# A transformer layer of eight batches: LayerNorm's subtraction moved into the weights, its scale into the copies out of PSUM

**Trace summary.** One profiled execution on the slowest core, in us unless ns is written; L12 is line 12 of the kernel. 1 busy time (PEld: TensorE's weight loads), 2 busy tenths in 40 slices (PEclk: granted clock), 3 DMA queues, 4 the chain that ended last, 5 costly groups with the idle time before them and its releaser, 6 DMA issues.

```text
span 411.1 us, 8832 instructions
## 1 busy us (share of the span) xinstructions
PE 384.1 (93%) x3280; PEld 335.4 (82%) x3280; DVE 309.6 (75%) x639; ACT 181.0 (44%) x386; POOL 89.5 (22%) x137
## 2 busy tenths in 40 slices
PE   3288999999999999999999999999999999999995
PEld 1177788988799888988799788998789887998794
DVE  3648876789847996689939897489957898358993
ACT  2137565624535343544445345453446345352220
POOL 5810130005300341005300143004400013000331
PEclk9999999999999999999999999999999999999997
DMA  6600010001010010101010010100010000100002
GB/s 196 202 3 3 0 54 2 0 2 55 2 53 0 17 41 0 51 0 53 0 51 0 0 53 0 51 0 26 26 41 10 0 0 0 53 2 2 1 7 96
DMA packets 8260, 11.82 MB, mean 29 GB/s; under 512 B 1050, under 2 KB 6960, under 8 KB 8240
## 3 DMA queue, kind: packets, MB, share of 16 engines
q1 hardware_dynamic: 6288, 5.94, 4.3%
q0 software_dynamic: 1536, 4.33, 3.6%
q10 hardware_dynamic: 416, 1.28, 1.0%
HBM read 7.36 MB, written 4.19 MB: 28 GB/s over the span
## 4 chain that ended last, share of the span: by engine, by line
PE 89%; DVE 4%; POOL 3%; issue 1%; ACT 1%; DMA 1%; DVEq 0%; SPq 0%
PE ps L366 83%; PE ps L413 4%; DVE y L858 3%; POOL emb L298 2%; PE ps L392 2%; DMA idx_sb<-in_idx 1%; ACT k_group L660 1%; POOL k_group L330 0%; POOL q_group L330 0%; DVE y_lo L866 0%; DVE wqkv_lo L972 0%; ACT y_hi L660 0%; POOL ln_rstd L323 0%; DVE ln L845 0%; PE ps L397 0%
## 5 line engine op out<-in xcount | busy, mean ns | idle before, releaser
L929 DVE TENSOR_TENSOR wts<-ps,cst 128x512 f32<-128x512 f32 x128 | 82.0, 682 | 5.2 <-PE ps L366 5.1
L366 PE MATMUL ps<-wo_hi,at_hi 128*128 128x256 f32 x256 | 73.7, 288 | 0.0
L660 ACT ACTIVATE at_hi<-ps 128x512 fp32r<-128x512 f32 x64 | 38.2, 597 | 79.9 <-PE ps L366 79.2
L320 POOL TENSOR_TENSOR ln_ve<-ln_mv,cst 128x2 f32<-128x2 f32 (+1 forms) x33 | 7.3, 222 | 299.8 <-DVE ln_mv L850 299.8
L366 PE MATMUL ps<-wo_lo,at_hi 128*128 128x256 f32 x256 | 72.2, 282 | 0.0
L366 PE MATMUL ps<-wo_hi,at_lo 128*128 128x256 f32 x256 | 72.1, 282 | 0.0
L660 ACT ACTIVATE V<-ps 128x352 f32<-128x352 f32 (+1 forms) x96 | 43.2, 452 | 63.9 <-PE ps L366 63.8
L366 PE MATMUL ps<-wts,V 128*64 128x128 f32 x1024 | 70.0, 279 | 0.0
L366 PE MATMUL ps<-wqkv_hi,y_hi 128*128 128x352 f32 x192 | 67.2, 350 | 1.7 <-DVE y_lo L866 1.7
L366 PEld LDWEIGHTS ps<-wts,V 128*64 128x64 f32 x1024 | 54.6, 137 | 16.0 <-issue 13.4
L366 PE MATMUL ps<-wqkv_lo,y_hi 128*128 128x352 f32 x192 | 62.5, 326 | 0.0
(11 more groups left out here) (83 smaller groups left out, 594.5 us busy)
## 6 DMA issues: line engine op xcount, KB each, us to landing
out_h<-outb SPq DMA_DIRECT2D x7, 512.0 KB, 2.8
V<-in_wqkv ACTq DMA_DIRECT2D x1, 1056.0 KB, 5.0
outb<-in_wo SPq DMA_DIRECT2D x1, 1024.0 KB, 7.8
emb<-in_table,idx_cur POOLq DMA_INDIRECT x32, 2.8
raw_ff<-in_wff SPq DMA_DIRECT2D x1, 256.0 KB, 2.7
out_h<-outb SPq DMA_DIRECT2D x1, 256.0 KB, 2.1
out_h<-outb SPq DMA_DIRECT2D x2, 128.0 KB, 1.7
cst<-in_consts ACTq DMA_DIRECT2D x1, 198.5 KB, 2.7
```

The source lines that it names most:

```text
L320: nc.gpsimd.tensor_tensor(ln_ve[which][:, c], ln_mv[which][:, c, 1], cols[0], ALU.add).then_inc(s_ve[which], 1)
L366: return nc.tensor.matmul(*args, skip_group_check=True, **kw)
L660: return nc.scalar.activation(dst, src, ACT.Copy)
L929: tt(wts[:, c % 2, g * HG:(g + 1) * HG, :], ps[:, 5 + n % 2, :].rearrange("p (h t) -> p h t", t=P), causal.unsqueeze(1).to_broadcast([P, H ...
```

**Starting point.**

| what | value |
|---|---|
| time, median of three runs | 412.8 us |
| the profiled execution's span | 411.1 us |
| TensorE busy | 384.1 us (93%) |
| VectorE busy | 309.6 us (75%) |
| ScalarE busy | 181.0 us (44%) |
| GpSimd busy | 89.5 us (22%) |
| `norm_apply` (L858), 64 instructions | 36.6 us, 0.612 each |
| `add_ffn` (L955) of 128x512, 15 instructions | 10.3 us, 0.688 each |
| share of the chain that ended last: TensorE, VectorE, GpSimd | 89%, 4%, 3% |
| TensorE busy in the stretch 100 to 148 us | 47.32 of 48.00 us |

**Computes.**

```python
h = W[x] + 2 * (lora_A[:, x] through lora_B)         # embedding and its low-rank part
n = (h - mean(h)) / sqrt(var(h) + 1e-5)              # LayerNorm 1
q, k, V = n @ W_Q, n @ W_K, n @ W_V                  # q, k: one number for each head
q, k = tanh(q) * pi/4, tanh(k) * pi/4
heads = (cos q * cumsum(cos k * V) + sin q * cumsum(sin k * V)) / (the same with V = 1, + 1e-6)
h = h + heads @ W_O
n = (h - mean(h)) / sqrt(var(h) + 1e-5)              # LayerNorm 2
h = h + n @ (W + up_aux @ lora_up @ lora_down @ down_aux).T + b
```

**Patch.** The mean is subtracted from each column of W_QKV and of the feed-forward weight, once, on chip: TensorE makes the column sums with a matrix of ones (`w_sums`, `ff_sums`), VectorE subtracts 1/256 of them (`centre`, `centre_ff`). A product of raw rows with such a weight equals the product of mean-free rows with the old one. `turn_y` then turns the raw rows h1 and h2, `norm_apply` is gone, and rstd enters as the scale of ScalarE's copies of V and of its tanh, and in `add_ffn`, which is now one instruction for each tile of 128 tokens. VectorE's list at the start is in a new order, and a few waits guard rstd, which now is read later.

```diff
+            def w_sums():
+                pe.wait_ge(s_wqkv, 16)
+                for j in range(3):
+                    for k in range(KD):
+                        last = mm(ps[:, j, 0:THIRD], ones, raw_qkv[:, k, j * THIRD:(j + 1) * THIRD],
+                                  start=(k == 0), stop=(k == KD - 1))
+                last.then_inc(s_wsum, 1)
+            def ff_sums():
+                pe.wait_ge(s_wff, 1)
+                for k in range(KD):
+                    last = mm(ps[:, 1, 0:D], ones, raw_ff[:, k, :], start=(k == 0), stop=(k == KD - 1))
+                last.then_inc(s_ffsum, 1)
...
-            def turn_y(which, y, b, pair):
-                pe.wait_ge(s_y[which], done(b, 2, pair + 1))
+            def turn_y(which, b, pair):
+                pe.wait_ge((s_h1, s_h2)[which], done(b, 2, pair + 1))
+                x = h1[:, b.parity, :, :] if which == 0 else h2
...
             low_rank()
             pe.wait_ge(s_cst, 16)
+            w_sums()
             b0 = Batch(0)
             do_turn_a(b0)
...
             for n in range(1, C):
                 qkv(b0, n)
+            ff_sums()
...
# ScalarE, v_copy
+                rstd = ln_rstd[0][:, c:c + 1]
+                act.wait_ge(s_rstd[0], done(b, 2, c // 2 + 1))
                 if j < 2:
-                    copy(V[:, c, j * THIRD:(j + 1) * THIRD], src).then_inc(s_vev, 1)
+                    nc.scalar.activation(V[:, c, j * THIRD:(j + 1) * THIRD], src, ACT.Copy, scale=rstd)\
+                        .then_inc(s_vev, 1)
                 else:
-                    copy(V[:, c, 2 * THIRD:HE], src[:, 0:VLAST])
-                    nc.scalar.activation(th[:, c, :], src[:, VLAST:THIRD], ACT.Tanh).then_inc(s_vev, 1)
+                    nc.scalar.activation(V[:, c, 2 * THIRD:HE], src[:, 0:VLAST], ACT.Copy, scale=rstd)
+                    nc.scalar.activation(th[:, c, :], src[:, VLAST:THIRD], ACT.Tanh, scale=rstd).then_inc(s_vev, 1)
...
# ScalarE, start: the hi part of W_QKV waits for the centring
-            act.wait_ge(s_wqkv, 16)
-            copy(wqkv_hi[:, 0, :], raw_qkv[:, 0, :]).then_inc(s_whi, 1)
             b0 = Batch(0)
             hi_of_turned(misc[:, 0:P], (s_atp, 1), s_ahi, (s_lball, 1))
+            act.wait_ge(s_wc, 1)
+            copy(wqkv_hi[:, 0, :], raw_qkv[:, 0, :]).then_inc(s_whi, 1)
+            act.wait_ge(s_wc, 2)
             copy(wqkv_hi[:, 1, :], raw_qkv[:, 1, :]).then_inc(s_whi, 1)
...
# VectorE: norm_apply and its calls are gone
-                for c in range(part.start, part.stop):
-                    last = nc.vector.tensor_scalar(y[:, c, :], x[:, c, :], ln_mv[which][:, c, 0:1],
-                                                   ln_rstd[which][:, c:c + 1], ALU.subtract, ALU.mult)
-                last.then_inc(s_y[which], 1)
...
# VectorE, add_ffn
-                tt(o, o, fed(b, pair)[:, 0:c.stop - c.start, :], ALU.add).then_inc(s_out, 1)
+                for c in range(part.start, part.stop):
+                    o = outb[:, b.parity, c, :]
+                    last = nc.vector.scalar_tensor_tensor(o, fed(b, pair)[:, c - part.start, :],
+                                                          ln_rstd[1][:, c:c + 1], o, ALU.mult, ALU.add)
+                last.then_inc(s_out, 1)
...
+            def centre(k):
+                dve.wait_ge(s_wsum, 1)
+                w = raw_qkv[:, k, :].rearrange("p (j n) -> p j n", n=THIRD)
+                nc.vector.scalar_tensor_tensor(w, ps[:, 0:3, 0:THIRD], -1.0 / D, w, ALU.mult, ALU.add).then_inc(s_wc, 1)
+            def centre_ff():
+                dve.wait_ge(s_ffsum, 1)
+                nc.vector.scalar_tensor_tensor(raw_ff, ps[:, 1, 0:D].unsqueeze(1).to_broadcast([P, KD, D]), -1.0 / D,
+                                               raw_ff, ALU.mult, ALU.add).then_inc(s_ffc, 1)
...
             a_to_stack(b0)
+            add_lora(b0, 0)
+            centre(0)
+            centre(1)
+            add_lora(b0, 1)
             weight_lo(1, wqkv_lo, raw_qkv, wqkv_hi, slice(0, 1))
-            add_lora(b0, 0)
+            y_lo(0, y1_hi, y1_lo, b0, 0)
+            weight_lo(2, wqkv_lo, raw_qkv, wqkv_hi, slice(1, KD)).then_inc(s_wdone, 1)
             norm_stats(0, h1[:, 0, :, :], (s_h1, 1), b0, 0)
-            add_lora(b0, 1)
-            norm_apply(0, h1[:, 0, :, :], y1, b0, 0)
             norm_stats(0, h1[:, 0, :, :], (s_h1, 2), b0, 1)
-            weight_lo(2, wqkv_lo, raw_qkv, wqkv_hi, slice(1, KD)).then_inc(s_wdone, 1)
-            y_lo(0, y1_hi, y1_lo, b0, 0)
-            norm_apply(0, h1[:, 0, :, :], y1, b0, 1)
+            y_lo(0, y1_hi, y1_lo, b0, 1)
...
# VectorE, batch 0, behind q_heads
+                if first:
+                    centre_ff()
                 stats(0, 0)
```

More of the change, by code:

```diff
@@ L123, in tower @@
         wff_hi, wff_lo = (sb(f"wff_{n}", [P, KD, D], F32R) for n in ("hi", "lo"))
-        lb_tiles = sb("lb_tiles", [P, C, D], F32R)
+        lb_tiles, lb_all = sb("lb_tiles", [P, C, D], F32R), sb("lb_all", [P, D])
         bias_sb = sb("bias_sb", [P, D])
@@ L131, in tower @@
         h2 = sb("h2", [P, C, D])
-        y1, y2 = sb("y1", [P, C, D]), sb("y2", [P, C, D])
         y1_hi, y1_lo = (sb(f"y1_{n}", [P, KD, T], F32R) for n in ("hi", "lo"))
@@ L161, in tower @@
         raw_da, raw_ua, raw_ld, raw_lu = (h2[:, i, :] for i in range(4))
-        raw_lb, low1, low2, lb2 = (y2[:, i, :] for i in range(4))
-        lb_all = y1[:, 0, :]
+        raw_lb, low1, low2, lb2 = (h1[:, 1, i, :] for i in range(4))
         ps = ctx.enter_context(nc.psum_tensor("ps", [P, 8, 512], F32))
@@ L197, in tower @@
         s_rstd = [sem(f"ln{i}_rstd") for i in (1, 2)]
-        s_y = [sem(f"y{i}_ready") for i in (1, 2)]
+        s_wsum, s_wc, s_ffsum, s_ffc = (
+            sem(n) for n in ("wqkv_sums_mm", "wqkv_centred", "wff_sums_mm", "wff_centred"))
         s_ytp = [sem(f"y{i}_turned") for i in (1, 2)]
@@ L317, in norm_rstd @@
                 pool.wait_ge(s_mv[which], done(b, 2, pair + 1))
+                if which == 0 and (b.reg is not None or b.fixed > 0):
+                    pool.wait_ge(s_vev, done(b + -1, N_THIRDS, N_THIRDS))
+                if which == 1 and is_end(b):
+                    pool.wait_ge(s_out, added(b + -1, min(pair, 1) + 1))
                 c = tiles(b, pair, which == 1)
@@ L413, in turn_y @@
                         last = nc.tensor.transpose(turned(which, b)[:, j * P:(j + 1) * P],
-                                                   y[:, c.start + i, k * P:(k + 1) * P], ident)
+                                                   x[:, c.start + i, k * P:(k + 1) * P], ident)
                 last.then_inc(s_ytp[which], 1)
@@ L547, in do_lora, with do_turn_y @@
                 with_misc(lora, b, pair, until=(s_h1, done(b, 2, pair + 1)))
-            def do_turn_y(which, y, b, pair):
-                with_misc(turn_y, which, y, b, pair, until=(s_ylo[which], done(b, 2, pair + 1)))
+            def do_turn_y(which, b, pair):
+                with_misc(turn_y, which, b, pair, until=(s_ylo[which], done(b, 2, pair + 1)))
             def do_ffn(b, pair):
@@ L561, in _ @@
                 do_lora(b0, pair)
-            do_turn_y(0, y1, b0, 0)
+            do_turn_y(0, b0, 0)
             pe.wait_ge(s_wdone, 1)
             qkv(b0, 0)
-            do_turn_y(0, y1, b0, 1)
+            do_turn_y(0, b0, 1)
             for n in range(1, C):
                 qkv(b0, n)
+            ff_sums()
             def between(b, c, g, first, last):
@@ L572, in between @@
                 if not last and (c, g) == (0, 1):
-                    do_turn_y(0, y1, nxt, 0)
+                    do_turn_y(0, nxt, 0)
                 if not first:
                     if (c, g) == (2, 2):
-                        do_turn_y(1, y2, prev, 0)
+                        do_turn_y(1, prev, 0)
                     if (c, g) == (3, 1):
-                        do_turn_y(1, y2, prev, 1)
+                        do_turn_y(1, prev, 1)
                     if (c, g) == (3, 3):
@@ L583, in between @@
                 if not last and (c, g) == (1, 2):
-                    do_turn_y(0, y1, nxt, 1)
+                    do_turn_y(0, nxt, 1)
                 if last and c > 0 and g % 2 == 1:
@@ L646, in _ @@
             e = Batch(BATCHES - 1)
-            turn_y(1, y2, e, 0)
+            turn_y(1, e, 0)
             out_proj(e, (C - 1) * PAIRS, C * PAIRS)
             ffn(e, 0)
-            turn_y(1, y2, e, 1)
+            turn_y(1, e, 1)
             pe.wait_ge(*misc_read.pop())
             ffn(e, 1)
-            turn_y(1, y2, e, 2)
+            turn_y(1, e, 2)
             ffn(e, 2)
@@ L709, in keep @@
                     act.wait_ge(s_h2b, done(b + -1, 2, 2))
-                    act.wait_ge(s_y[1], done(b + -1, 2, 2))
+                    act.wait_ge(s_stats[1], done(b + -1, 2, 2))
+                    act.wait_ge(s_ytp[1], done(b + -1, 2, 2))
                 copy(h2[:, :, :], h1[:, b.parity, :, :]).then_inc(s_keep, 1)
@@ L807, in run @@
```

(25 more changed lines are left out.)

**Outcome.** Change in run time: +1.3%.

The changed kernel takes 418.05 us (417.48 to 420.03, five runs) against 412.97 us before (412.7 to 413.07): 1.3% slower, ratio 1.013 with a 95% interval of 1.011 to 1.015. The forecast was 411.8 us, in a range of 409.8 to 413.8. The profiled launch of the changed kernel was the slowest of its five (420.03 us), so that what is read from its trace is somewhat more than what the median shows.

A forecast was written before the change was run, and what follows sets the result against it. The prediction took TensorE to bound the kernel from the first products on. Its terms, -4.8 + 2.4 + 1.2 + 0.7 - 0.3, made about -0.8 us, or 412.0; leaning slightly lower, it forecast 411.8 us, range 409.8 to 413.8.

The forecast's parts named there:

- 3.6 us at the start: Start, before the batches: weight column sums and centring delay the first product by 2.4 us; feed-forward sums and centring add 1.2.
- the split addition: Final addition, between halves of the feed-forward product: two instructions instead of one may show 0.1 us in seven batches, +0.7.
- 4.8 us of waits that go: Steady batches: TensorE's wait before turning the second half of y2, for VectorE's normalisation, goes; -4.8 us in seven waits.
- worst case: Sums at the low clock throughout, start longer by 6 us, split addition holding TensorE in every batch: 414.5 us.
- The tail: The end of the kernel: its change stays within -0.3 us.
- 36.6 us: Work taken off VectorE: beyond the wait that goes, the rest was hidden behind TensorE and buys nothing.

**Why the prediction was wrong.**

**The main cause: TensorE's loop was moved to where its jump back has to wait for instructions.** TensorE runs six of the eight batches as a loop of two, with two jumps back. In the kernel before they cost nothing. In the changed kernel TensorE stands still for 2.45 and 2.11 us at them with no engine to wait for, and the two batches that hold them take 51.07 and 50.74 us where the others take 46.9: 8.0 us in the profiled execution, the slowest of five. With TensorE's loop written out and all else as changed, the kernel took 411.56 us instead of 418.05, which is 6.5 us; the same edit of the kernel before took 412.72, no change. And the kernel before, with nothing but 32 instructions of padding ahead of TensorE's loop, as many as the change adds there for the column sums, took 419.25 us instead of 412.73. Both ways the two jumps are worth about 6.5 us.

**What the jump waits for is instructions.** TensorE's instruction queue moved 13 packets of 16,384 bytes in the kernel before, 31 in the changed one and 31 in the padded one: nine more for each jump. The trace has the time of each packet. In the kernel before none moves from 152 to 352 us, that is, from before the first jump to the end of the loop. In the changed kernel one packet starts at each jump, at 165.20 and 263.19 us. It has landed at 166.63 and 264.28, and 1.5 us after each landing TensorE goes on (168.15, 265.78). The padded kernel shows the same: landed at 164.46 and 261.54, on again at 165.97 and 263.10. Packets alone cost nothing: with the loop written out 26 of them moved and TensorE never stood. With 224 further instructions of padding in the changed kernel, which make 256 with its 32, the packets fell to 14 and the jump's batch to 46.87 us, though the padding itself made the start 11.8 us longer. So the place of the loop decides, and 256 instructions on it is as good as at first.

The Trainium skill, "Runtime: NRT & Kernel Launch", section "Instruction fetch mechanics", says that TensorE holds 2,048 instructions, refilled first in, first out in blocks of 256 (16 KiB), and that a branch taken to a target outside the current window of two blocks has to wait for the fetch. The packets' size, the stall and the return at 256 agree; the window of two blocks doesn't for TensorE, since its jump over some 1,644 matmuls and weight loads (411 of each in each of two batches) was free in two places of three. No run here shows the 2,048. A body of that length spans one block more or less by where it begins, which would explain that 32 instructions tip it; this, and why the whole pass is then fetched anew, was not tested.

**A stall costs more than itself.** After the first stall of 2.45 us the products of the changed kernel came every 0.29 us for 3.4 us, at a granted clock of 0.50 (1.2 GHz), and then every 0.16. After the second, of 2.11 us, a like stretch ran from 267.2 to 270.5 us. Each costs about 1.7 us, and so 4.6 us of standing became 8.0 us. In the padded kernel before, the first stall, of 2.40 us, brought no such stretch, and that batch lost only 2.7 us; the second did, and lost 3.9. The kernels without a stall have no such stretch between the start and the last products.

**The step that failed.** The prediction added up what the change adds and takes away by durations: 3.6 us at the start, 0.1 us a batch for the split addition, and 4.8 us of waits that go. It put the place of TensorE's loop at nothing, without a reason: code that runs once, ahead of the loop, was priced by its 3.6 us and not by what it moves. In its place the runs show two jumps back that cost about 6.5 us, as much as the whole distance from 411.8 to 418.05. Its worst case, 414.5 us by a longer start and a held addition, didn't hold the jumps either.

**The other terms were near.**
- The wait of each steady turn on the normalised rows, forecast to go and to bring 4.8 us in seven batches: it went, and the turn behind it is 0.19 us shorter as well (0.44 for 0.63). A batch fell from 47.38 to 46.89 us, 0.5 us and not 0.6 (4.8 less 0.7 over seven batches). The first batch, which had no such wait to lose, took 0.37 us longer.
- Two things take some of it back. The final addition, now two instructions (0.88 us for 0.69), holds the second half of the feed-forward product: it begins 0.34 us after the product ahead of it, where 0.16 is usual; 0.1 had been forecast. And the copies with a scale are 0.1 us longer than plain ones (0.554 us for 128x352, 0.46 before), the tanh likewise (0.28, 0.19 before); the k sums behind them begin 0.19 and not 0.12 us after the product ahead of them, and the turn of k comes 0.91 and not 0.81 us after the k sums begin. This had not been counted.
- The start, forecast at +3.6 us (2.4 before the first product, 1.2 for the feed-forward sums): +3.3 us in the changed kernel's launch, +2.3 us with TensorE's loop written out, where the low clock ended some 3.4 us earlier. The sums of the weights took 5.55 us; the turn behind them came at 16.35 us (16 forecast), the first product at 25.33 (25.9).
- The tail, forecast at -0.3: from the seventh batch on the chain is 2.1 us shorter. Of that 0.5 is the seventh batch, 0.7 the wait for the normalised rows that is gone in the eighth as well (5.25 us from turn to turn for 5.95), and 0.7 that the last six products took 0.99 us and not 1.66, at a granted clock of 1.00 and not 0.50. That 0.7 isn't owed to the change: in the padded kernel before, they took 0.99 us too. The first two belong to the waits, so that some 0.2 us are left to set beside the 0.3.

Without the jumps the sum came out: 411.56 us for the changed kernel against 412.72 for the old one, both written out, is -1.2 us; -0.8 to -1.0 had been forecast. That it fits so closely is in part luck: the start cost less than forecast, the batches gave back less, and the clock of single launches moves the start and the end by up to about 1 us.

**What to carry to other kernels.**

Instructions ahead of a large loop also move the loop: before a gain or a loss is put down to a change, look for waits on "issue" at the loop's jump, in every iteration, and then at the instruction queue's packets; a list written out moves more of them (26 here) without a stall. Padding the old kernel by as many instructions as the change adds is a cheap control, and writing the loop out takes the risk away (here at no cost: 412.72 us for 412.73). Of 36.6 us taken from an engine that isn't the bottleneck, the steady batches here gave back only 0.5 us each: the wait that TensorE had been seen to have, less what the new forms cost.

**What was unexpected of the hardware.**

- A loop's jump back over some 1,644 matmuls and weight loads was free, stalled by 2.1 to 2.5 us, or was free again, with 0, 32 or 256 more instructions ahead of it.
- Reading a satisfied wait isn't free for TensorE: 140 of them, in 70 instructions, held it 7.3 us, 0.1 us for each instruction; at the head of the list 168 of them, in 84 instructions, put the first product off from 4.89 to 9.88 us. In the trace these instructions follow each other every 0.11 us.
- A ScalarE copy out of PSUM with a scale from memory took 0.554 us for 128x352 where the plain one took about 0.46.
